# A graph network on one core: an unchecked scatter, ranks from signs, table steps one group later, small loads one stage earlier

## The chip, the cores and the metric

The kernel runs on one core of one Trainium2 chip. The metric is device microseconds of one execution, lower is better. The version before took 2892.84 us (median of 3 runs, 2889.46 to 2898.82).

## The reference

A graph of 3125 nodes with 64 features and 53125 edges (sorted by destination) goes through four layers, each with a residual and a layer norm:

```
x = norm(x + hops(x))        # 10 rounds: h = 0.9 * D^-1/2 A D^-1/2 h + 0.1 * x
x = norm(x + weighted(x))    # (1+eps) x + sum over edges (no self loops) of w * x[col]
x = norm(x + attention(x))   # 3 layers: a = sigmoid(relu([hx[dst],hx[src],attr] Wa1 + ba1) Wa2 + ba2)
                             #   msg = a * (hx[src] + relu(attr We1 + be1) We2 + be2); sum per dst, norm, relu, + h
x = norm(x + last(x))        # 3 propagations with normalised weights, each times two 64x64 matrices
```

## The kernel before, in words

Nodes lie in 25 blocks of 128, so an edge belongs to one of 625 buckets (destination block, source block). The fast path, which these inputs take, needs at most 128 edges in a bucket. It has stages, each one a block of all engines, one after the other:

1. `edges_in` and `count_edges` load the edges as 416 tiles of 128, split block and place, turn the fields so that an edge is a partition, and count the edges of each bucket and tile group. `key_rows` and `blk_rows` go to DRAM, where the next stage reads them back spread over the partitions.
2. `send_and_build`. First the rank loop, 16 chunks (`q`) of 26 tiles. SyncE loads the chunk's keys (1664 KB, two buffers) and, for the first four chunks, the blocks (`s.blks`, one buffer). VectorE compares all keys of a tile with each partition's key (`same_key`, line 2154), multiplies by the triangle `later` (2157), TensorE sums the columns against ones (2323), and VectorE makes slot numbers from it (2161 to 2177). GpSimd then sends each tile with one indirect DMA to `bucket_slots` in DRAM (2123), 416 in all; the padding edges have an index past the table and are dropped by a bounds check. After half chunks (13 tiles) GpSimd waits for the landing and raises `chunk_landed`.
   Then the build loop, 25 destination blocks of 7 units. SyncE loads a block's records (2108) once the half chunks that hold them have landed (`g.chunks`), two blocks ahead at most. VectorE, ScalarE and TensorE make one-hot matrices, counts and weights, which are stored to `hot_rows` and `weight_rows`. From block 23 on ScalarE waits for all 32 half chunks. VectorE and ScalarE run both loops in program order: ScalarE starts with the build only, VectorE starts it after the 16th chunk.
3. `hop_layer`, ten sweeps on TensorE over counts kept on the chip. SyncE is idle in it, except for the first 9 weight rows at its end.
4. `weighted_layer` (`row_sweeps` with `first=FirstSteps`): 25 rows of 1600 KB in a ring of 9. After the 9 that are there, SyncE first issues 56 small loads (`raw_loads`, 2752 to 2758) and only then the other 16 rows (2577), each when its slot is free. VectorE clears a diagonal block in each row (2647). Ahead of row 10 it runs `more_vector`, which needs the small loads and the records (`setup_recs`).
5. `attention`: 3 layers of 25 blocks of 7 groups (`q`). TensorE gathers group q (2984 to 2990), sums group q-3 (3004). In every second block of the loop it also turns the last finished pair of blocks (3015) at q = 4 and multiplies it by the next layer's tables (3020) at q = 5; ScalarE copies both results out at the same places of its own order. VectorE finishes that pair in its groups q = 2 and 3 (`norm`, parts 3 and 4, line 3255).
6. `last_layer_by_rows`: three sweeps over rows in a ring of 11, with a squared norm at the end.

The order of work on each engine is the program's; semaphores join the engines. The bounds check and the waits that matter stand in these lines:

```
for j in range(C2):                                     # GpSimd, after indexed >= q + 1
    nc.gpsimd.indirect_dma_start(out=g.bucket_slots[:, :], ..., bounds_check=last_row, oob_is_err=False)
since(sp, same_ready, q - 1)                            # SyncE, ahead of the load of keys q
act.wait_ge(chunk_landed, 2 * NCH)                      # ScalarE, in blocks 23 and 24
```

Of the kernel before, what the change touches and what calls it, by code (L numbers as in the profile page):

```python
# [14 lines left out]
D = 64  # L15
# [70 lines left out]
def edges_in(nc, g, S, tables, extra, prefix):  # L86

    R, NG, B = S.group_rows, S.groups, S.blocks
    with ExitStack() as ctx:
# [51 lines left out]
        def _(dve):  # L141
# [21 lines left out]
            ).then_inc(split, 1)  # L163
# [1803 lines left out]
class Send:  # L1967

    def __init__(self, S, sb):
# [4 lines left out]
        self.same = sb("same_key", [P, 2, C2, P], BF16)  # L1974
        self.ones = sb("ones", [P, 1], BF16)
# [7 lines left out]
        self.extra_f = sb("extra_f", [P, C2])  # L1983

# [20 lines left out]
def send_and_build(nc, g, S, edge_memory, counts_memory, rows_memory):  # L2005
# [13 lines left out]
    with ExitStack() as ctx:  # L2019
# [12 lines left out]
        key_col, later = weight_ps[:, 0, 0:T], weight_ps[:, 1, 0:P]  # L2032
# [8 lines left out]
        same_ready = sem("same_key_ready")  # L2041
        ranked = sem("ranked")
# [42 lines left out]
        def _(sp):  # L2085
            for q in range(NCH):
# [6 lines left out]
                since(sp, same_ready, q - 1)  # L2093
# [18 lines left out]
        def _(pool):  # L2112
            last_row = pool.to_reg(S.fast_tiles * P - 1)

# [4 lines left out]
            for q in range(NCH):  # L2119
                pool.wait_ge(indexed, q + 1)  # L2120
                for j in range(C2):
                    c = q * C2 + j
                    nc.gpsimd.indirect_dma_start(  # L2123
                        out=g.bucket_slots[:, :], out_offset=bass.IndirectOffsetOnAxis(ap=g.index[:, c:c + 1], axis=0),
                        in_=g.rec[:, c, :], in_offset=None, bounds_check=last_row, oob_is_err=False,
# [6 lines left out]
        def _(dve):  # L2132
            nc.vector.memset(g.x[:, B - 1, :], 0.0).then_inc(x_zeroed, 1)
            nc.vector.tensor_scalar(later, g.iota_free[:, :], g.iota_part[:, 0:1], None, ALU.is_gt).then_inc(own, 1)
            nc.vector.memset(s.ones[:, :], 1.0)
            nc.vector.scalar_tensor_tensor(out=key_col, in0=g.dst_blk[:, :], scalar=float(B), in1=g.src_blk[:, :],
                                           op0=ALU.mult, op1=ALU.add).then_inc(own, 1)
            nc.vector.tensor_scalar(s.to_extra[:, :], g.src_blk[:, :], -1.0, float(B), ALU.mult, ALU.add).then_inc(own, 1)
            dve.wait_ge(own, 3)
            nc.vector.tensor_scalar(s.off[:, :], key_col, 0.0, no_slot, ALU.is_lt, ALU.mult).then_inc(own, 1)  # L2140
# [5 lines left out]
            for q in range(NCH):  # L2146
                h = q % 2
                cols = slice(q * C2, (q + 1) * C2)
                if q < SETS:
# [4 lines left out]
                nc.vector.tensor_tensor(s.same[:, h, :, :], s.keys[:, h, :].rearrange("p (t e) -> p t e", e=P),  # L2154
                                        key_col[:, cols].unsqueeze(2).broadcast_to([P, C2, P]), ALU.is_equal).then_inc(same_ready, 1)
                dve.wait_ge(same_ready, q + 1)
                nc.vector.tensor_tensor(s.same[:, h, :, :], s.same[:, h, :, :], later.unsqueeze(1).broadcast_to([P, C2, P]),
# [152 lines left out]
        def _(pe):  # L2310
            for q in range(NCH):
# [9 lines left out]
                for j in range(C2):  # L2321
                    at = CH * B + j % CH
                    mm = nc.tensor.matmul(look_ps[h][:, j // CH, at:at + 1], s.same[:, h, j, :], s.ones[:, :], start=True, stop=True)
# [1436 lines left out]
```

## Time and profile before

| | us |
|---|---|
| median of 3 runs | 2892.84 |
| profiled execution, its own time | 2893.68 |
| its span | 2890.9 |
| TensorE busy | 2420.0 (84%) |
| VectorE busy | 2009.9 (70%) |
| ScalarE busy | 846.5 (29%) |
| GpSimd busy | 591.8 (20%) |

Times are microseconds from the start of the span. DMA-issuing instructions appear as SPq or ACTq rows and are not counted as busy. A row of the timeline gives start, duration, engine, line, operation, output and inputs, count, and in brackets the idle time ahead of it and what ended that. Several instructions can be merged in one row; its duration is then the whole stretch, or the sum.

### The profile page before, as it was taken

The page shows a single profiled execution, that of the slowest core. Times are in us where ns is not written, and L with a number is a line of the kernel's source. Part 1 is how long each engine was busy: PE and PEld are TensorE (multiplying, and loading weights), DVE is VectorE, ACT ScalarE, POOL GpSimd, SP SyncE. Part 2 cuts the span into 40 slices and gives each one's busy share as a digit, 9 for nine tenths or more (in the row PEclk, how much of TensorE's full clock was granted, in tenths as well). Part 3 has the DMA queues.
Part 4 walks back from the last instruction along what each step waited for, and adds up shares of the span by engine and source line. Part 5 has one row for each costly group of instructions (what it writes and reads, how often), then busy time and mean ns, then how long its engine had stood idle before and what let it go on. Part 6 is the DMA issues. An engine that isn't in the chain of part 4 may idle for free. (4 is left out here: it accounts for less than half of the span.)

```text
span 2890.9 us, 85185 instructions
## 1 busy us (share of the span) xinstructions
PE 2420.0 (84%) x31941; PEld 2169.1 (75%) x31942; DVE 2009.9 (70%) x5233; ACT 846.5 (29%) x2461; POOL 591.8 (20%) x1022
## 2 busy tenths in 40 slices
PE   1011888887999999977999999899998999977997
PEld 1011888886999999943899998899997999973443
DVE  6788999998434444352888888788887898973002
ACT  1000788786000000000433333333333333330001
POOL 0377777770000000000011112111111010010000
PEclk7555899999999999998899999999999999998998
DMA  1743666665000000265333334333332333319665
GB/s 52 216 166 111 204 224 222 222 225 188 2 2 2 2 2 2 106 248 253 128 116 134 112 128 176 109 134 110 130 133 82 135 134 134 133 55 404 291 254 202
DMA packets 119592, 410.66 MB, mean 142 GB/s; under 512 B 33180, under 2 KB 58584, under 8 KB 96984
## 3 DMA queue, kind: packets, MB, share of 16 engines
q1 hardware_dynamic: 49266, 314.32, 29.0%
q10 hardware_dynamic: 56806, 92.10, 8.9%
q0 software_dynamic: 13312, 1.30, 0.6%
q8 instruction: 151, 2.47, 0.4%
q14 instruction: 57, 0.47, 0.1%
HBM read 313.86 MB, written 93.79 MB: 141 GB/s over the span
## 5 line engine op out<-in xcount | busy, mean ns | idle before, releaser
L3004 PE MATMUL e_z_ps<-e_weighted_hot,e_edge 128*128 128x128 f32 x3900 | 553.7, 284 | 29.9 <-PE e_edge_ps L2990 14.9
L3207 DVE TENSOR_SCALAR e_weighted_hot<-iota_free,att_dst_loc,e_attention 128x128 f32<-128x128 f32 x1950 | 563.8, 351 | 0.8 <-ACT e_attention L3082 0.7
L2984 PE MATMUL e_edge_ps<-e_node_parts,e_hot_in 128*128 128x128 bf16 (+1 forms) x5850 | 539.2, 220 | 11.2 <-POOLq L3173 10.3
L3004 PEld LDWEIGHTS e_z_ps<-e_weighted_hot,e_edge 128*128 128x128 f32 x3900 | 479.3, 193 | 41.3 <-issue 22.9
L2987 PE MATMUL e_edge_ps<-e_node_parts,e_hot_in 128*128 (+1 forms) x5850 | 489.7, 193 | 0.0
L2123 POOL DMA_INDIRECT bucket_slots<-sent_rec,sent_index x416 | 408.7, 982 | 229.9 <-issue 124.3
L2984 PEld LDWEIGHTS e_edge_ps<-e_node_parts,e_hot_in 128*128 128x128 bf16 x5850 | 395.0, 99 | 21.6 <-POOLq L3173 11.7
L3079 ACT COPY e_edge<-e_edge_ps 128x256 f32<-128x256 f32 (+1 forms) x525 | 187.6, 357 | 716.8 <-DVE e_scored L3194 643.3
L2987 PEld LDWEIGHTS e_edge_ps<-e_node_parts,e_hot_in 128*128 128x128 bf16 x5850 | 356.5, 98 | 0.0
L3194 DVE SCALAR_TENSOR_TENSOR e_scored<-e_edge_ps,att_wa 128x256 f32<-128x256 f32 (+1 forms) x525 | 211.0, 402 | 79.4 <-PE e_edge_ps L2990 70.7
L2499 DVE TENSOR_REDUCE fast_hop_total<-chip_hop_ps 128x320 f32<-128x960 f32 x50 | 57.9, 1157 | 297.9 <-PE chip_hop_ps L2430 297.9
L3199 DVE TENSOR_REDUCE e_logit<-e_scored 128x4 f32<-128x256 f32 (+1 forms) x525 | 210.4, 401 | 46.8
L2430 PE MATMUL chip_hop_ps<-fast_parts_even,first_rows 128*128 128x192 bf16 x2250 | 195.0, 251 | 24.7 <-DVE fast_parts_even L2448 12.7
L2430 PEld LDWEIGHTS chip_hop_ps<-fast_parts_even,first_rows 128*128 128x128 bf16 x2250 | 191.6, 100 | 28.0 <-issue 15.2
L3080 ACT ACTIVATE e_edge<-e_edge_ps 128x256 f32<-128x256 f32 (+1 forms) x525 | 196.6, 374 | 0.0
L2990 PE MATMUL e_edge_ps<-att_w_attr,e_attr_in 128*128 128x128 bf16 x1950 | 195.7, 220 | 0.0
L2233 DVE TENSOR_TENSOR build_hots<-build_held_ps,build_recs 128x1024 bf16<-128x1024 f32 x150 | 182.5, 1216 | 14.7 <-PE build_weight_ps L2365 14.5
L2365 PE MATMUL build_weight_ps<-build_src_w,build_dst_f 128*128 128x128 f32 x1200 | 185.1, 301 | 4.3 <-ACT build_dst_f L2288 3.6
L2430 PE MATMUL chip_hop_ps<-fast_parts_odd,first_rows 128*128 128x192 bf16 x2250 | 186.4, 246 | 0.0
L2430 PEld LDWEIGHTS chip_hop_ps<-fast_parts_odd,first_rows 128*128 128x128 bf16 x2250 | 185.7, 98 | 0.0
L3147 POOL TENSOR_TENSOR e_newton<-e_inv 128x2 f32<-128x2 f32 (+1 forms) x117 | 23.0, 196 | 776.0 <-DVE e_inv L3240 760.8
L2724 ACT ACTIVATE setup_root<-setup_var 128x5 f32<-128x5 f32 x5 | 1.0, 208 | 564.0 <-DVE setup_var L2791 564.0
(347 smaller groups left out, 3621.6 us busy)
## 6 DMA issues: line engine op xcount, KB each, us to landing
e_hot_in<-hot_rows SPq DMA_DIRECT2D x75, 1664.0 KB, 6.5
last_rows<-weight_rows SPq DMA_DIRECT2D x32, 1600.0 KB, 16.1
first_rows<-weight_rows SPq DMA_DIRECT2D x25, 1600.0 KB, 20.2
hot_rows<-build_hot_out ACTq DMA_DIRECT2D x150, 256.0 KB
weight_rows<-build_w_out ACTq DMA_DIRECT2D x150, 256.0 KB
last_early_rows<-weight_rows SPq DMA_DIRECT2D x21, 1600.0 KB, 17.5
send_keys<-key_rows SPq DMA_DIRECT2D x16, 1664.0 KB, 6.8
e_attr_in<-attr_cols SPq DMA_DIRECT2D x75, 224.0 KB, 6.9
```

The source lines that it names most:

```text
L2123: nc.gpsimd.indirect_dma_start(out=g.bucket_slots[:, :], out_offset=bass.IndirectOffsetOnAxis(ap=g.index[:, c:c + 1], axis=0), in_=g.rec[: ...
L2365: mm = nc.tensor.matmul(weight_ps[:, u % 2, to * P:(to + 1) * P], dst_at(b, of)[:, t, :], src_at(b, of)[:, t, :], start=(k == 0), stop=(k ...
L2430: mm = nc.tensor.matmul(ps[:, place(m + (p + q) % 2 * 8)], counts.at(q * G + m, k * P, (k + 1) * P), parts[p][:, k, :, :].rearrange("p t d ...
L2984: nc.tensor.matmul(place[:, D:3 * D], hot_at(r, 0, j), of(j if j < B else b, k, slice(D, 3 * D)), start=(t % 2 == 0 and k == 0), stop=Fals ...
L2987: nc.tensor.matmul(place[:, D:2 * D], hot_at(r, 1, j), of(b, k, slice(0, D)), start=False, stop=False, skip_group_check=True)
L2990: mm = nc.tensor.matmul(edge_ps[:, s, t, 0:2 * D], attr_in[:, r, q * P:(q + 1) * P], w.attr[:, t, l, :], start=False, stop=(t % 2 == 1), s ...
L3004: mm = nc.tensor.matmul(z_ps[:, r, 0:P], edge[:, q, t, :], weighted[:, q, t, :], start=(q == 0 and t == 0), stop=(4 * q + t == J - 1))
L3079: nc.scalar.copy(edge[:, q, 0:k, 0:D], edge_ps[:, s, 0:k, 2 * D:3 * D])
L3080: nc.scalar.activation(edge[:, q, 0:k, D:2 * D], edge_ps[:, s, 0:k, 0:D], ACT.Relu).then_inc(edge_done, 1)
L3194: nc.vector.scalar_tensor_tensor(out=scored[:, s, 0:k, :], in0=edge_ps[:, s, 0:k, D:2 * D], scalar=0.0, in1=w.wa2[:, l, :].unsqueeze(1).br ...
L3199: nc.vector.tensor_reduce(logit[:, q, 0:k], scored[:, s, 0:k, :], AX.X, ALU.add).then_inc(scored_done, 1)
L3207: ins = nc.vector.tensor_scalar(weighted[:, q, t, :], g.iota_free[:, :], w.dst_loc[:, bass.ds(tile, 1)], att[:, q, t:t + 1], ALU.is_equal, ...
```

## The change

Six edits in one. (a) The keys sent to DRAM are multiplied by 128 and the place in the tile is added. (b) In the rank loop the second VectorE pass is gone; ScalarE makes the sign of key minus own place (26 activations a chunk, each with a per-partition bias), VectorE one comparison with the next key, and TensorE sums both with columns 0.5 and -1. (c) The indirect DMAs have no bounds check; padding edges go to 128 spare rows behind the table. (d) The 56 small loads are issued by SyncE at the start of the hop layer, into memory of their own that VectorE zeroes there. (e) In the attention loops turn and table steps stand at q = 5 and 6 for q = 4 and 5. (f) The last layer's squares use a free buffer (`scaled[1]`) for one of their own.

```diff
@@ edges_in (only for the fast path)
+                nc.vector.scalar_tensor_tensor(out=key_f[:, :, :], in0=key_f[:, :, :], scalar=float(P),
+                                               in1=g.iota_free[0:R, :].unsqueeze(1).broadcast_to([R, NG, P]),
+                                               op0=ALU.mult, op1=ALU.add).then_inc(split, 1)
@@ send_and_build, SyncE
-                since(sp, same_ready, q - 1)
+                since(sp, lower_ready, q - 1)
+                since(sp, order_ready, q - 1)
@@ GpSimd
-                        out=g.bucket_slots[:, :], ...
-                        in_=g.rec[:, c, :], in_offset=None, bounds_check=last_row, oob_is_err=False,
+                        out=g.bucket_rows[:, :], ...
+                        in_=g.rec[:, c, :], in_offset=None,
@@ VectorE, ahead of the rank loop
+            nc.vector.tensor_scalar(s.negative[:, :], key_col, -float(P), g.iota_part[:, 0:1], ALU.mult, ALU.subtract).then_inc(places_ready, 1)
+            nc.vector.tensor_scalar(next_key, key_col, float(P), float(P), ALU.mult, ALU.add).then_inc(places_ready, 1)
@@ VectorE, rank loop
-                nc.vector.tensor_tensor(s.same[:, h, :, :], <keys>, <key_col>, ALU.is_equal).then_inc(same_ready, 1)
-                dve.wait_ge(same_ready, q + 1)
-                nc.vector.tensor_tensor(s.same[:, h, :, :], s.same[:, h, :, :], <later>, ALU.mult).then_inc(ranked, 1)
+                nc.vector.tensor_tensor(s.lower[:, h, :, :], <keys>, <next_key>, ALU.is_ge).then_inc(lower_ready, 1)
@@ ScalarE, ahead of the build
+            act.wait_ge(places_ready, 2)
+            for q in range(NCH):
+                act.wait_ge(keys_in[q % 2], q // 2 * 16 + 16)
+                since(act, looked, q - 1)
+                for j in range(C2):
+                    sign = nc.scalar.activation(s.order[:, q % 2, j, :], s.keys[:, q % 2, j * P:(j + 1) * P], ACT.Sign,
+                                                bias=s.negative[:, q * C2 + j:q * C2 + j + 1])
+                sign.then_inc(order_ready, 1)
@@ TensorE, rank loop
-                pe.wait_ge(ranked, q + 1)
+                pe.wait_ge(lower_ready, q + 1)
+                pe.wait_ge(order_ready, q + 1)
                 for j in range(C2):
-                    mm = nc.tensor.matmul(<out>, s.same[:, h, j, :], s.ones[:, :], start=True, stop=True)
+                    nc.tensor.matmul(<out>, s.lower[:, h, j, :], s.count[:, 0:1], start=True, stop=False)
+                    mm = nc.tensor.matmul(<out>, s.order[:, h, j, :], s.count[:, 1:2], start=False, stop=True)
@@ hop_layer: SyncE and VectorE, at the start
+            g.raw.loads(sp)
+            nc.vector.memset(g.raw.raw[:, :, :], 0.0).then_inc(g.raw.zeroed, 1)
@@ row_sweeps, SyncE
-                if first and n == ring:
-                    first.raw_loads(sp)
@@ attention, TensorE and ScalarE alike
-                    if q in (4, 5) and not fixed and r == (l + 1) % 2 and l < L - 1:
-                        (turn_later if q == 4 else tables_later)(l, i - 1)
+                    if q in (5, 6) and not fixed and r == (l + 1) % 2 and l < L - 1:
+                        (turn_later if q == 5 else tables_later)(l, i - 1)
```

Names in angle brackets stand for the same views as before.

## Rows read from the trace of the kernel before

**Rows 1.** Windows: us, then busy us (count) of each engine, granted clock, DMA share.

```profile
109.00:262.00 153.00, 22.48 (x702) 20.76 (x702) 134.23 (x147) 0.00 (x0) 116.99 (x117) 0.50 0.56 183
450.00:640.00 190.00, 164.39 (x2167) 154.28 (x2163) 180.60 (x326) 155.39 (x287) 144.61 (x149) 0.93 0.67 224
```

**Rows 2.** Timeline of one chunk of the rank loop.

```profile
173.03 3.62 DVE L2154 TENSOR_TENSOR send_same_key<-send_keys,build_weight_ps 128x3328 bf16<-128x3328 f32 x1
176.68 3.62 DVE L2157 TENSOR_TENSOR send_same_key<-send_same_key,build_weight_ps 128x3328 bf16<-128x3328 bf16 x1
180.36 0.85 PE L2323 MATMUL build_turn_ps<-send_ones,send_same_key 128*128 128x1 bf16 x26 [9.42 <-DVE send_same_key L2157]
...
183.92 0.19 DVE L2177 TENSOR_TENSOR sent_index<-send_row_f,send_extra_f 128x26 uint32<-128x26 f32 x1
184.15 3.62 DVE L2154 TENSOR_TENSOR send_same_key<-send_keys,build_weight_ps 128x3328 bf16<-128x3328 f32 x1
```

**Rows 3.** Timeline of the stages' start and the first chunks.

```profile
26.71 0.69 DVE L160 SCALAR_TENSOR_TENSOR key_f<-dst_blk_f,src_blk_f 104x512 f32<-104x512 f32 x1
...
93.33 1.95 DVE L2151 TENSOR_SCALAR send_hot_turned<-send_blks,iota_of_group 128x3328 bf16<-128x3328 f32 x1 [7.35 <-DMA send_blks<-blk_rows]
...
112.00 0.42 SPq L2095 DMA_DIRECT2D send_keys<-key_rows  x1
...
124.51 3.62 DVE L2154 TENSOR_TENSOR send_same_key<-send_keys,build_weight_ps 128x3328 bf16<-128x3328 f32 x1 [1.05 <-DMA send_keys<-key_rows]
```

**Rows 4.** Timeline, ScalarE: a table load, two copies in a row, a copy, a biased activation.

```profile
36.42 1.28 ACT L1874 ACT_TABLE_LOAD   x1 [36.42 <-PEq L89]
...
38.17 0.21 ACT L1877 COPY of_all_groups<-ident 32x32 f32<-32x32 f32 x1
38.29 0.21 ACT L1879 COPY of_groups_ahead<-ident 32x32 f32<-32x32 f32 x1
...
1480.02 0.27 ACT L3087 COPY e_sums_turned<-e_z_ps 128x128 f32<-128x128 f32 x1
...
1482.25 0.30 ACT L3082 ACTIVATE e_attention<-e_logit,att_ba 128x4 f32<-128x4 f32 x1
```

**Rows 5.** The scatter: the tile view (ns min/median/max, first and last start), then the timeline.

```profile
L2123 POOL DMA_INDIRECT bucket_slots<-sent_rec,sent_index x416: 971/972/2745, 108.5 to 643.4; - x139
...
112.86 0.97 POOL L2123 DMA_INDIRECT bucket_slots<-sent_rec,sent_index  x1 [0.30 <-issue]
```

**Rows 6.** Timeline, VectorE: first operation of build blocks 0, 22, 23; the stage's end.

```profile
286.64 0.21 DVE L2201 COPY build_held_ps<-build_recs 128x26 f32<-128x26 f32 x1
...
653.21 0.20 DVE L2201 COPY build_held_ps<-build_recs 128x26 f32<-128x26 f32 x1
...
669.01 0.20 DVE L2201 COPY build_held_ps<-build_recs 128x26 f32<-128x26 f32 x1
...
702.09 0.24 DVE L2245 TENSOR_REDUCE degrees<-build_deg_ps 128x25 f32<-128x75 f32 x1 [0.71 <-PE build_weight_ps L2365]
```

**Rows 7.** Timeline of the weighted layer: small loads, row loads, first products, last rows cleared.

```profile
1255.65 0.31 SPq L2755 DMA_DIRECT2D setup_raw<-in_L_gnn_b_e_dram  x1
...
1274.53 44.69 SPq L2577 DMA_DIRECT2D first_rows<-weight_rows  x16
...
1262.72 7.43 PE L2603 MATMUL by_weight_acc<-first_rows,fast_x 128*64 128x128 f32 x28 [11.02 <-DVE first_rows L2647]
...
1343.10 0.29 DVE L2647 TENSOR_TENSOR first_rows<-first_rows,off_diagonal 128x128 f32<-128x128 f32 x1 [3.54 <-DMA first_rows<-weight_rows]
1346.91 0.29 DVE L2647 TENSOR_TENSOR first_rows<-first_rows,off_diagonal 128x128 f32<-128x128 f32 x1 [3.52 <-DMA first_rows<-weight_rows]
```

**Rows 8.** Attention: a turn and table step of the loop, then all waits for the pair.

```profile
1484.11 0.38 PE L3015 MATMUL e_node_ps<-ident,e_h_pair 128*64 128x128 f32 x2 [0.37 <-DVE e_h_pair L3255]
...
1486.54 0.82 PE L3020 MATMUL e_node_ps<-att_w_table,e_h_turned 65*128 65x192 f32 x4
...
  DVE e_h_pair L3255: 23.3, 26
```

More of the change, by code:

```diff
@@ L1983, in __init__ @@
         self.extra_f = sb("extra_f", [P, C2])
+        self.spare = sb("spare_row", [P, 1])
 class Counts:
@@ L2031, in send_and_build @@
         look_ps = [turn_ps.bitcast(F32), count_ps]
-        key_col, later = weight_ps[:, 0, 0:T], weight_ps[:, 1, 0:P]
+        next_key, key_col = weight_ps[:, 0, 0:T], weight_ps[:, 1, 0:T]
         iota = held_ps[:, 0:P]
@@ L2153, in _ @@
                 since(dve, looked, q - 1)
[L2154 to L2158 removed]
+                dve.wait_ge(places_ready, 2)
+                nc.vector.tensor_tensor(s.lower[:, h, :, :], s.keys[:, h, :].rearrange("p (t e) -> p t e", e=P),
+                                        next_key[:, cols].unsqueeze(2).broadcast_to([P, C2, P]), ALU.is_ge).then_inc(lower_ready, 1)
                 dve.wait_ge(looked, q + 1)
@@ L2176, in _ @@
                 dve.wait_ge(steps_done, q * NS + 5)
-                nc.vector.tensor_tensor(g.index[:, cols], s.row_f[:, :], s.extra_f[:, :], ALU.add).then_inc(indexed, 1)
+                nc.vector.scalar_tensor_tensor(out=g.index[:, cols], in0=s.row_f[:, :], scalar=s.spare[:, 0:1], in1=s.extra_f[:, :],
+                                               op0=ALU.min, op1=ALU.add).then_inc(indexed, 1)
                 dve.wait_ge(indexed, q + 1)
@@ L2679, in __init__, with loads @@
         self.dst_loc = sb("dst_loc", [P, S.fast_tiles])
+class RawWeights:
+    def __init__(self, nc, g, S, ctx, right):
+        self.g, self.S = g, S
+        self.raw = right("setup_raw", [P, S.layers, P])
+        self.zeroed = ctx.enter_context(semaphore(nc, "setup_zeroed"))
+        self.raw_in = ctx.enter_context(semaphore(nc, "setup_raw_in"))
+    def loads(self, sp):
+        g, raw, L = self.g, self.raw, self.S.layers
+        sp.wait_ge(self.zeroed, 1)
+        for j in range(4):
+            for cols, of, bias in ((slice(0, D), g.W_e1, g.b_e1), (slice(D, P), g.Wa1[:, 2 * D:2 * D + 3, :], g.ba1)):
+                sp.dma_start(raw[32 * j:32 * j + 3, :, cols], bias.unsqueeze(0).broadcast_to([3, L, D])).then_inc(self.raw_in, 16)
+                for c in range(6):
+                    at = 32 * j + 3 + 3 * c
+                    sp.dma_start(raw[at:at + 3, :, cols], of.rearrange("l e d -> e l d")).then_inc(self.raw_in, 16)
 class FirstSteps:
@@ L2748, in load_records @@
                       g.bucket_slots[:, :].rearrange("(p t) f -> p (t f)", p=P)).then_inc(self.recs_in, 16)
-    def raw_loads(self, sp):
-        g, raw, L = self.g, self.raw, self.S.layers
-        sp.wait_ge(self.zeroed, 1)
-        for j in range(4):
-            for cols, of, bias in ((slice(0, D), g.W_e1, g.b_e1), (slice(D, P), g.Wa1[:, 2 * D:2 * D + 3, :], g.ba1)):
-                sp.dma_start(raw[32 * j:32 * j + 3, :, cols], bias.unsqueeze(0).broadcast_to([3, L, D])).then_inc(self.raw_in, 16)
-                for c in range(6):
-                    at = 32 * j + 3 + 3 * c
-                    sp.dma_start(raw[at:at + 3, :, cols], of.rearrange("l e d -> e l d")).then_inc(self.raw_in, 16)
     def turn_weights(self, pe, bank):
@@ L3116, in body @@
                         (turned_later if q == 2 else table_later)(l - 1, PAIRS - 2)
-                    if q in (4, 5) and not fixed and r == (l + 1) % 2 and l < L - 1:
-                        (turned_later if q == 4 else table_later)(l, i - 1)
+                    if q in (5, 6) and not fixed and r == (l + 1) % 2 and l < L - 1:
+                        (turned_later if q == 5 else table_later)(l, i - 1)
             def high_part(p):
```

49 lines of the change are left out of this document (26 added, 23 removed).

## The prediction, made before the changed kernel ran

> **What bounds the kernel now.** I read the page's slices first (which engine is full when), then windows over the stages that the change touches, then the timeline inside them. In the rank loop VectorE is busy 134 of 153 us, ScalarE does nothing, TensorE idles at a clock of 0.50 [rows 1]. So the loop is a chain: compare, mask, TensorE sums, VectorE indexes, next chunk. One chunk takes 184.15 - 173.03 = 11.1 us [rows 2]. The build that follows is also VectorE's: 180.6 of 190 us [rows 1]; its 25 blocks run from 286.64 to 702.09, about 16.6 us each [rows 6]. The scatter runs beside both, from 108.5 to 643.4, one transfer every 1.28 us (0.97 plus 0.30 of issue) [rows 5]; it delays nothing now, since block 23, the first one that needs all of it, starts at 669.0 [rows 6]. The weighted layer waits for its rows: late in it one lands every 3.81 us and VectorE waits 3.5 us for each [rows 7]. Attention is TensorE's, with VectorE close behind.
>
> **Rank loop (a, b).** Removed: one pass of 3.65 us a chunk (start to start) [rows 2]. Added on the path: 26 more matmuls, 0.85 us at the low clock [rows 2]. The two index steps that change form stay one operation each. Chunk after: 11.1 - 3.65 + 0.85 = 8.3 us, a gain of 2.8.
>
> ScalarE must keep up. No Sign with a bias column over 128 columns is in the trace. Nearest: an activation with a bias column takes 0.30 at 4 columns, a copy 0.27 at 128 and 0.21 at 32, and of two copies in a row the second starts 0.12 after the first, an overlap of 0.09 [rows 4]. So 0.30 plus some 0.08 for the columns minus 0.09: 0.29 each, 7.5 us for 26. Bounds: 0.18 (the copy's 0.27 less the overlap), 4.7 us; and 0.38 with no overlap, 9.9 us. I take 7.5: the row with the bias column is the nearest. That is under 8.3, and ScalarE may run a chunk ahead, so it is hidden, with 0.8 us to spare; without that cover each chunk costs what ScalarE takes.
>
> The Trainium skill ("ScalarE: Activation LUTs", What ACT_TABLE_LOAD costs) puts an ACTIVATE with a bias column at 280 ns plus 0.833 ns a column, with some 93 ns of overlap: 0.29 us here, 7.6 us a chunk, which would leave the sum as it is. It also says that a switch to another table set costs about 2.7 us with its drain, twice the bare load row; by that the first chunk would come 1.4 us later still.
>
> The first four chunks are another matter, as they wait for loads. In chunk 0 the keys are there at 97.9 (97.2 plus 0.7 for the extra key operation, as long as the one in [rows 3]). ScalarE ends at 97.9 + 1.3 (a table load, [rows 4]) + 7.5 = 106.7, later than VectorE's 101.5, and with 52 matmuls the first index comes about 3 us later than now; the scatter starts at 111.5 for 108.5. In chunks 1 to 3 the keys bind: those of chunk 2 are issued at 112.0 and used at 124.5, 12.5 us behind a load of blocks [rows 3], and they can only be issued after the chunk before has freed the single block buffer. Following the same 12.5 us through, chunks 2 and 3 are ready at 139.6 and 151.4, chunk 4 starts at 151.4 where it now starts at 150.9. So four chunks lose 0.5 us, twelve gain 2.8 each: the loop ends 33.5 us earlier. Keys of later chunks need some 7 us and have more than that. The two new set-up operations on 416 columns lie in VectorE's 7.35 us wait [rows 3]; without that cover they would cost 1.2. The low bound of ScalarE's cost takes the loss of the first chunks away: then 41; with the high bound (9.9 a chunk) the gain is 12 x 1.2 less 5 in the first chunks, some 9.
>
> **Scatter (c), and what is late next.** The build starts 33.5 us earlier, its block 23 at 635.5. From the destinations of the inputs, block 22 needs 409 tiles (31 half chunks) and block 23 all. If a transfer still takes 1.28 us, tile 409 goes out at about 636 and the last at 646. With 3 to 4 us for landing and loading the records, block 22 starts at 640 instead of 619.7, and block 23 at 656. Then only 13 us of the 33.5 are left. All 33.5 are kept if tile 409 is 20 us earlier, which is 0.05 us off each 1.28. The trace has no unchecked transfer. Bounds: nothing off; and the 0.30 of issue off, of which 0.05 would already be enough. The check is per edge, 128 in a transfer, inside the 0.97; it need only be a twentieth of that. I take "more than 0.05 off", without being able to fix it from a row. Spare rows are hit by 123 edges of one tile, nothing in time. So 33.5.
>
> **Small loads (d).** SyncE's 56 issues fill 1255.65 to 1274.53 and only then the 16 rows are asked for [rows 7]. The first slot is free when the first pair of products ends, 1262.72 + 7.43 = 1270.2. Loads then go out back to back, so the chain of rows starts 4.3 us earlier and, being bound by its transfers (3.81 a row), ends 4.3 earlier. What could be late next: VectorE's step ahead of row 10, which needs the records, asked for on ScalarE's queue at the same time as now; products from row 10 on then start nearly as now, and need 5.6 us a pair against 7.7 for two transfers, so the transfers still end last. In the hop layer the 56 issues (19 us) lie beside 540 us of an otherwise idle queue. The zeroing of 0.4 us moves from one path to another and cancels. Gain 4.3; bounds 0 and 5.
>
> **Attention (e).** TensorE waits for the pair 23.3 us in 26 steps [rows 8]. But the four steps at the layers' joints, which hold the long waits, don't move. The 22 in the loops (11 in each of two layers) wait 0.37 us each [rows 8]. One group later the pair has been ready for 2 us: 22 x 0.37 = 8.1 us. The table step then stands behind group 6, which has 2 tiles for 4; ScalarE's copy of the turned pair must fit in about 2 us, and by the rows' spacing it does by a few tenths. If not, 0.3 comes back each time. I take 8; bounds 0 and 12. GpSimd's splitting starts a group later and has a block's time until it is needed.
>
> **Buffer (f).** The same operations on the same sizes, its old reader two sweeps back: nothing.
>
> **Sum.** 33.5 + 4.3 + 8 = 46 off the profiled execution's 2893.7 (2890.9 of span and 2.8 around it): 2848. The median is 0.8 below that execution, which I leave out: 2848.
>
> **Rivals.**
> 1. *The scatter keeps its pace and becomes the bound.* For: the cadence is so even (971 to 972 ns, rows 5) that it may be a fixed cost, with the 0.30 outside the descriptor work. Against: a check is work. 13 + 4.3 + 8 = 25, so 2868.
> 2. *ScalarE sets the rank loop.* For: 26 small activations with bias columns, only 0.8 us to spare. Against: the overlap that the copies show. With 9.9 us a chunk 9 + 4 + 8 = 21, so 2872; a milder 8.8 us would cost 6 and give 2854.
> 3. *Slower.* The unchecked form takes another way through GpSimd's software and is slower per transfer. As the scatter would already be the bound at today's pace, every 0.01 us more costs 4.1 us; the 25 us of rival 1 are eaten at 0.06 more, and at 0.10 more the time is 2909. For: only that the form isn't in the trace. Against: it has less to do.
> 4. *Ranks much faster than I say* (ScalarE at its low bound): 41 + 4 + 8 = 53, so 2840, or 2836 with attention at its bound.
>
> **Chances.** The forecast, within some 7 us: 0.50. Rival 1, with paces between: 0.20. Rival 2: 0.10. Rival 3: 0.05. Rival 4: 0.13. The rest 0.02. The range runs from 2832, rival 4 with a little more, to 2876, past rivals 1 and 2. A measurement here can tell about 0.3%, 9 us, from no change. All cases but the third are beyond that: faster 0.93, same 0.03, slower 0.04.
>
> **What would show it.** Right: chunks of 8.3 us from the fifth on; line 2123 at under 1.23 us from start to start; the first build block at about 253 and block 23 at 635; the first row load of the weighted layer near 1270 less the shift; no idle ahead of line 3015 in the loops. Wrong: VectorE's first operation of blocks 22 and 23 behind a wait for records; TensorE in the rank loop waiting for the signs; a wait ahead of line 3020. The forecast is wrong as a whole if the build doesn't move with the rank loop.

## The result, and the profile after

The changed kernel takes **2853.1 us** (median of 4 runs, 2850.35 to 2856.36) for 2891.79 of the kernel before in the same session: a ratio of 0.9863, 95% interval 0.9842 to 0.9884. A second time, later, it took 2853.52, ratio 0.9856 (0.9837 to 0.9876). Forecast: 2848, range 2832 to 2876. The total is near, but two of its four terms are wrong, and a gain of 6.5 us that stands nowhere in the forecast fills part of the gap: that the total is within 5 us is luck in part.

The profiled execution has a span of 2853.8 (2890.9 before). Its stages against [rows 6 to 8]:

| | before | after | change of the stage | forecast |
|---|---|---|---|---|
| first operation of build block 0 | 286.64 | 254.79 | -31.9 | -33.5 |
| from there to block 24 | 398.2 | 408.5 | +10.4 | 0 |
| block 24 to VectorE's last sum of the hop stage | 567.0 | 560.4 | -6.5 | 0 |
| from there to the first fold of the weighted layer | 103.0 | 103.2 | +0.2 | -4.3 |
| attention, from that fold on | 1248.6 | 1238.8 | -9.8 | -8 |
| last layer, to the end | 287.6 | 288.1 | +0.5 | 0 |

**Rank loop.** Timeline (start, duration, engine, line, operation): ScalarE and TensorE in chunk 0, TensorE in chunk 3, VectorE's start of chunk 4, then VectorE in a later chunk and TensorE in the next. These answer to [rows 2, 3].

```profile
98.25 7.70 ACT L2299 ACTIVATE send_order_of_edges<-send_keys,send_negative_place 128x128 bf16<-128x128 f32 x26 [36.00 <-DMA send_keys<-key_rows]
...
106.09 0.16 PE L2344 MATMUL build_turn_ps<-send_rank_columns,send_lower_key 128*128 128x1 bf16 x1 [9.05 <-ACT send_order_of_edges L2299]
...
149.02 0.16 PE L2344 MATMUL build_count_ps<-send_rank_columns,send_lower_key 128*128 128x1 bf16 x1 [4.52 <-ACT send_order_of_edges L2299]
...
153.49 3.62 DVE L2166 TENSOR_TENSOR send_lower_key<-send_keys,build_weight_ps 128x3328 bf16<-128x3328 f32 x1
...
169.88 3.62 DVE L2166 TENSOR_TENSOR send_lower_key<-send_keys,build_weight_ps 128x3328 bf16<-128x3328 f32 x1
175.14 0.90 DVE L2170 TENSOR_TENSOR send_picked<-build_turn_ps,src_hot 128x325 f32<-128x325 f32 x2 [1.64 <-PE build_turn_ps L2345]
177.77 0.25 DVE L2188 SCALAR_TENSOR_TENSOR sent_index<-send_row_f,send_spare_row,send_extra_f 128x26 uint32<-128x26 f32 x1
178.05 3.62 DVE L2166 TENSOR_TENSOR send_lower_key<-send_keys,build_weight_ps 128x3328 bf16<-128x3328 f32 x1
...
181.73 0.18 PE L2344 MATMUL build_count_ps<-send_rank_columns,send_lower_key 128*128 128x1 bf16 x1 [5.83 <-DVE send_lower_key L2166]
```

A chunk is 178.05 - 169.88 = 8.17 us for 11.1. The signs take 7.70 a chunk, 0.296 each, and from the fifth chunk on they are hidden: TensorE was released by VectorE in 11 of those 12 chunks, as at 181.73. In each of the first four chunks it waits for the signs, until 106.09, 118.19, 137.09 and 149.02, and chunk 4 starts at 153.49, where the kernel before had it at 150.75.

**Scatter and build.** First the tile view of `bucket_slots` from 600 us on (ns min/median/max, first and last start): the last 33 transfers and SyncE's last three loads of records, those of blocks 22, 23 and 24. Then the whole scatter's row, then the timeline with VectorE's first operation of blocks 22, 23 and 24. They answer to [rows 5, 6].

```profile
L2131 POOL DMA_INDIRECT bucket_slots<-sent_rec,sent_index x33: 954/958/962, 600.0 to 640.4; - x33
L2118 SPq DMA_DIRECT2D build_recs<-bucket_slots x3: 319/319/320, 626.2 to 645.7; - x3
```

```profile
L2131 POOL DMA_INDIRECT bucket_slots<-sent_rec,sent_index x416: 954/958/2740, 110.8 to 640.4; - x139
```

```profile
628.17 0.21 DVE L2213 COPY build_held_ps<-build_recs 128x26 f32<-128x26 f32 x1 [6.16 <-DMA build_recs<-bucket_slots]
646.70 0.21 DVE L2213 COPY build_held_ps<-build_recs 128x26 f32<-128x26 f32 x1 [1.54 <-DMA build_recs<-bucket_slots]
663.33 0.20 DVE L2213 COPY build_held_ps<-build_recs 128x26 f32<-128x26 f32 x1
```

The mean step is (640.4 - 110.8) / 415 = 1.276 us, for (643.4 - 108.5) / 415 = 1.289 before. The unchecked transfer saves 0.013 us, a hundredth. Blocks 22 and 23 wait for their records, 7.7 us in the two brackets, and of the 31.9 us that the build starts earlier 21.5 are left at block 24 (the other 2.7 us of the loss are not put down to a wait here). A second execution of the same kernel shows which of the two sets the end. VectorE came to block 22 at 612.9 there, 9 us sooner than in the first, and stood 14.2 us, and yet block 24 began at 662.31, only 1.0 us earlier:

```profile
627.07 0.21 DVE L2213 COPY build_held_ps<-build_recs 128x26 f32<-128x26 f32 x1 [14.21 <-DMA build_recs<-bucket_slots]
```

**Hop stage.** TensorE's timeline at the turns of its loop of five: before, then after. In the kernel before each of the four turns has a second break, after 18 products.

```profile
929.92 1.65 PE L2430 MATMUL chip_hop_ps<-fast_parts_even,first_rows 128*128 128x192 bf16 x18 [2.15 <-DVE fast_hop_total L2499]
933.09 35.80 PE L2430 MATMUL chip_hop_ps<-fast_parts_even,first_rows 128*128 128x192 bf16 x432 [1.52 <-issue]
1037.11 2.43 PE L2430 MATMUL chip_hop_ps<-fast_parts_even,first_rows 128*128 128x192 bf16 x18 [2.22 <-issue]
1040.40 37.82 PE L2430 MATMUL chip_hop_ps<-fast_parts_even,first_rows 128*128 128x192 bf16 x432 [0.86 <-issue]
```

```profile
908.87 37.29 PE L2453 MATMUL chip_hop_ps<-fast_parts_even,first_rows 128*128 128x192 bf16 x450 [2.55 <-issue]
1014.64 37.28 PE L2453 MATMUL chip_hop_ps<-fast_parts_even,first_rows 128*128 128x192 bf16 x450 [2.48 <-issue]
```

The first 450 products of a turn take 37.3 us when nothing breaks them and the clock holds, and 39.0 to 41.1 in the four turns of the kernel before. Part of that is the clock: the granted clock is 1.00 from 926 to 967 us, where the turn takes 1.65 + 1.52 + 35.80 = 39.0, and 0.92 from 1034 to 1078, where it takes 2.43 + 0.86 + 37.82 = 41.1. No edit touches this loop.

**Weighted layer.** Small loads gone, the rows are asked for 7.6 us after the first products (1241.82, 1234.2) and not 11.8 [rows 7]. But see the records and TensorE (timeline; the landing time is from the tile view of `setup_recs`):

```profile
1234.19 7.61 PE L2625 MATMUL by_weight_acc<-first_rows,fast_x 128*64 128x128 f32 x28 [10.53 <-DVE first_rows L2669]
1241.82 58.79 SPq L2599 DMA_DIRECT2D first_rows<-weight_rows  x16
1246.08 0.48 ACTq L2786 DMA_DIRECT2D setup_recs<-bucket_slots  x1
1270.14 0.75 DVE L2843 COPY att_dst_loc<-setup_recs 128x650 f32<-128x650 f32 x1 [18.32 <-DMA setup_recs<-bucket_slots]
1280.30 1.30 DVE L2669 TENSOR_TENSOR first_rows<-first_rows,off_diagonal 128x128 f32<-128x128 f32 x6
1280.94 45.69 PE L2625 MATMUL by_weight_acc<-first_rows,fast_x 128*64 128x128 f32 x210 [16.28 <-DVE first_rows L2669]
1315.79 0.29 DVE L2669 TENSOR_TENSOR first_rows<-first_rows,off_diagonal 128x128 f32<-128x128 f32 x1 [3.54 <-DMA first_rows<-weight_rows]
```

The records land 24.0 us after their issue, now 4.3 us behind the first of the 16 rows; before, the two were issued together, at 1274.5 and 1274.6, and the records took 14.4. TensorE stands 16.3 us, then works 45.7 us without one wait to the end of the products: it ends last, not the rows, whose last one was there at 1315.8.

**Attention.** TensorE's waits over the stage: us, times, longest. They answer to [rows 8].

```profile
PE e_z_ps L3031 <- PE e_edge_ps L3017: 21.3, 71, 0.3
PE e_node_ps L3042 <- DVE e_h_pair L3282: 12.7, 4, 4.7
PE e_z_ps L3031 <- DVE e_weighted_hot L3234: 7.3, 3, 5.7
PE e_node_ps L3047 <- ACT e_h_turned L3119: 0.7, 2, 0.3
```

The 22 short waits for the pair are gone (23.3 us in 26 to 12.7 in 4), and with them 21 waits for VectorE's `e_weighted_hot` (14.0 in 24 before); short waits for `e_edge_ps` came in their place (14.9 in 50 before). Sum: -10.6 - 6.7 + 6.4 = -10.9. The copy of the turned pair fits, 0.7 us in 2 as before.

### The profile page after: what moved, and what is told of

Read it like the earlier page. It is cut to its first block and busy times, and to the rows that moved or that the text cites. A ratio compares the mean times of both kernels' runs of the same rounds, so it can differ in the third digit from the quotient of the medians.

```text
span 2853.8 us, 86480 instructions
## 1 busy us (share of the span) xinstructions
PE 2426.7 (85%) x32357; PEld 2184.2 (77%) x32358; DVE 1936.2 (68%) x5221; ACT 970.8 (34%) x2877; POOL 588.8 (21%) x1022
## 5 line engine op out<-in xcount | busy, mean ns | idle before, releaser
L3011 PE MATMUL e_edge_ps<-e_node_parts,e_hot_in 128*128 128x128 bf16 (+1 forms) x5850 | 541.2, 220 | 11.4 <-POOLq L3200 10.4
L3234 DVE TENSOR_SCALAR e_weighted_hot<-iota_free,att_dst_loc,e_attention 128x128 f32<-128x128 f32 x1950 | 547.0, 342 | 1.3 <-ACT e_attention L3109 0.9
L2245 DVE TENSOR_TENSOR build_hots<-build_held_ps,build_recs 128x1024 bf16<-128x1024 f32 x150 | 182.5, 1217 | 16.4 <-PE build_weight_ps L2387 16.4
```

The lines of the kernel that those rows point to most:

```text
L3011: nc.tensor.matmul(place[:, D:3 * D], hot_at(r, 0, j), of(j if j < B else b, k, slice(D, 3 * D)), start=(t % 2 == 0 and k == 0), stop=Fals ...
L3234: ins = nc.vector.tensor_scalar(weighted[:, q, t, :], g.iota_free[:, :], w.dst_loc[:, bass.ds(tile, 1)], att[:, q, t:t + 1], ALU.is_equal, ...
```

## The experiments

Each was timed beside the kernel before on the same chip, and each ratio is to that. The stages of all are in the table behind them.

**e1: the check back.**

```diff
-                        in_=g.rec[:, c, :], in_offset=None,
+                        in_=g.rec[:, c, :], in_offset=None, bounds_check=last_row, oob_is_err=False,
```

> The changed kernel with the bounds check back on every transfer (limit at the last spare row, so nothing is dropped). Theory A, from the changed kernel's trace: the check costs 0.013 us of a transfer's 1.289, and the scatter is what the last build blocks wait for. Then the last transfer starts at about 646 for 640.4, block 23 at about 652 for 646.7, and the time is 5 to 6 us more, 2859 for 2853. Theory B, the prediction's: the check is worth more than 0.05 us and something else slows the unchecked form; then 20 us more, 2873. Theory C: the 0.013 belongs to the place or the other load, not to the check: pace unchanged, same time within 1 us.

Measured: 2857.85 us, ratio 0.9872 (0.9858 to 0.9886). The scatter's row:

```profile
L2133 POOL DMA_INDIRECT bucket_slots<-sent_rec,sent_index x416: 972/974/2749, 110.5 to 646.7; - x139
```

Step 1.292, last transfer 6.3 us later, block 24 at 669.1 for 663.3. Theory A: the check costs 0.016 us a transfer, and nearly all that it delays the scatter by arrives at block 24 (5.8 us). In the medians 4 to 5 of these show, 1 us less than the theory asked for; where the rest goes is not shown.

**e2: edit (c) alone, on the kernel before.**

```diff
-                        out=g.bucket_slots[:, :], ...
-                        in_=g.rec[:, c, :], in_offset=None, bounds_check=last_row, oob_is_err=False,
+                        out=g.bucket_rows[:, :], ...
+                        in_=g.rec[:, c, :], in_offset=None,
```

> The kernel before with edit (c) alone: no bounds check, padding edges in the 128 spare rows. Theory A (in the kernel before the scatter is hidden): the pace goes to 1.276 us, the last transfer starts at about 638 for 643.4, no build block moves, and the time is that of the kernel before within 1 us, 2891. Theory B: the unchecked form takes less from VectorE, which builds beside it: blocks shorter than 16.8 us and a time 3 us or more lower. TensorE's code is that of the kernel before, so the short breaks 18 matmuls after each turn of the hop loop (0.4 to 1.5 us) should stay.

Measured: 2895.99 us against 2895.09, ratio 1.0003 (0.9995 to 1.0012). The last transfer starts at 638.9 for 643.4, and no block of the build comes earlier (block 24 starts at 691.2 for 684.8 in the profiled execution, which at 2904.42 us is the slowest of the 12). Theory A. Alone (c) is worth nothing; behind (b) it is worth what the scatter's end is worth, 4 to 5 us by e1.

**e3: edit (e) undone.**

```diff
-                    if q in (5, 6) and not fixed and r == (l + 1) % 2 and l < L - 1:
+                    if q in (4, 5) and not fixed and r == (l + 1) % 2 and l < L - 1:
```

The line behind it changes with it, and so do the same two in ScalarE's order.

> The changed kernel with edit (e) undone: turn and table steps at q = 4 and 5 again. Theory A: the attention stage gets back all that it gained, 9.8 us, most of it the 22 waits of some 0.37 us for the pair; the waits for e_h_pair are 26 again with some 23 us; time 2863. Theory B: the waits only account for 8 of it and moved waits (for e_z_ps) belong to something else: 8 us or less, 2859 to 2861. Theory C: the stage's gain is chance from one execution to another: under 3 us.

Measured: 2867.29 us, ratio 0.9906 (0.9892 to 0.992), 12 to 14 us over the changed kernel. The waits are back:

```profile
PE e_node_ps L3042 <- DVE e_h_pair L3282: 22.4, 26, 4.7
PE e_z_ps L3031 <- DVE e_weighted_hot L3234: 14.2, 25, 5.7
```

More than theory A's 9.8. Over all profiled executions of this study attention is 1250.4 us with the steps at q = 4 and 5 (4 executions, 1248.6 to 1252.4) and 1237.7 with q = 5 and 6 (10 executions, 1235.9 to 1239.6): the edit is worth 12.7.

**e4: edit (d) undone.**

```diff
             for n, (b, s, after, at) in enumerate(loads):
+                if first and n == ring:
+                    g.raw.loads(sp)
```

> The changed kernel with edit (d) undone: SyncE issues the 56 small loads in the weighted layer again, ahead of its 16 rows. Theory A: the rows' 4.2 us are not on the path that ends last in the changed kernel; the records are, since they land 24.0 us after their issue when rows 9 on are in flight already, and 14.4 when these come later. Then the records land near 14 us again, TensorE's wait ahead of row 10 shrinks from 16.3 to some 7 us, and the time is the same within 1 us. Theory B, the prediction's: the rows end last, and the time is 4.3 us more, 2857.5.

Measured: 2851.87 us, ratio 0.9854 (0.984 to 0.9868), not slower. VectorE's wait for the records, from the tile view of `setup_recs`:

```profile
L2844 DVE COPY att_dst_loc<-setup_recs x1: 767/767/767, 1261.9 to 1261.9; 128x650 f32<-128x650 f32 x1
its engine sat idle before it (us, times) until:
  DMA setup_recs<-bucket_slots: 6.9, 1
```

6.9 us where the changed kernel waits 18.3, and the layer takes 91.8 us from first products to first fold, for 92.7 and 90.5 in the two executions of the changed kernel. Theory A: (d) as it stands gives nothing.

**e5: the records first.**

```diff
+                first.load_records(act)
                 first.roots_and_loads(act)
-                first.load_records(act)
```

> The changed kernel with one move: ScalarE's queue issues the load of the records (setup_recs) at the start of the weighted layer, ahead of its own small loads, 22 us earlier than now. Theory A (the records, landing 24.0 us after their issue, are what ate the small loads' gain): VectorE no longer waits at dst_loc, TensorE's 16.3 us wait ahead of row 10 is gone, the rows' transfers end last again and end 4 us earlier than in the kernel before; the time is 3 to 5 us less than the changed kernel's. Theory B: the records take the rows' place in the DMA engines, the first rows land later, and the gain is under 1 us.

Measured: 2846.66 us, ratio 0.9833 (0.9817 to 0.9849), 6.9 less than the changed kernel in the same session. TensorE's timeline late in the layer:

```profile
1280.86 5.59 PE L2625 MATMUL by_weight_acc<-first_rows,fast_x 128*64 128x128 f32 x28 [1.80 <-DVE first_rows L2669]
1288.53 5.59 PE L2625 MATMUL by_weight_acc<-first_rows,fast_x 128*64 128x128 f32 x28 [2.08 <-DVE first_rows L2669]
1296.23 5.59 PE L2625 MATMUL by_weight_acc<-first_rows,fast_x 128*64 128x128 f32 x28 [2.11 <-DVE first_rows L2669]
```

The records land 7.6 us after their issue, VectorE doesn't wait, and TensorE is back on the rows, one pair every 7.7 us. The layer takes 84.6 us. Theory A, and 2 us above the top of what it asked for.

**e6: the keys of chunk 0 ahead of its blocks.**

```diff
+            load_keys(0)
             for q in range(NCH):
                 if q < SETS:
...
+                if q:
+                    load_keys(q)
```

`load_keys` is the load of a chunk's keys with its two waits, as it stood at the end of the loop. VectorE's comparison of chunk 0 stands ahead of its one-hot pass as well.

> The changed kernel with the keys of chunk 0 loaded ahead of the blocks of chunk 0, and VectorE's comparison of that chunk ahead of its one-hot pass. Theory A (the scatter sets the end of the build, so only its start counts): signs start some 5 us earlier, first transfer at about 106 for 110.8, last one at about 636 for 640.4; the build starts up to 4 us later, as the single block buffer is freed later, and yet block 23 starts 3 to 5 us earlier, and the time is 3 to 5 us less than the changed kernel's. Theory B (VectorE and the build set the end): the time follows the build's start and is 0 to 4 us more.

Measured: 2845.08 us, ratio 0.983 (0.9814 to 0.9847), 8.4 less than the changed kernel. Tile views of the transfers and of VectorE's first operation in the blocks:

```profile
L2136 POOL DMA_INDIRECT bucket_slots<-sent_rec,sent_index x416: 957/962/2457, 105.8 to 635.8; - x139
```

```profile
L2223 DVE COPY build_held_ps<-build_recs x25: 198/201/206, 258.0 to 656.9; 128x26 f32<-128x26 f32 x25
```

The build starts 3 to 4 us later (258.0 for 254.8 and 254.0) and its block 24 comes 5.4 to 6.4 us earlier (656.9 for 663.3 and 662.3). Theory A in its mechanism: once the rank loop is short, the start of the scatter counts, not that of the build. The 8.4 us are 3 more than its top. Some 2 us of the profile lie in the hop loop (530.2 for 532.0 and 532.3), which this edit doesn't touch and which differs as much between executions of other kernels; the rest is not located.

**e7: the kernel before with a longer TensorE stream.**

```diff
+                pe.wait_ge(hot_ready, min(q + 1, SETS))
                 for j in range(C2):
-                    mm = nc.tensor.matmul(<out>, s.same[:, h, j, :], s.ones[:, :], start=True, stop=True)
+                    for _ in range(2):
+                        mm = nc.tensor.matmul(<out>, s.same[:, h, j, :], s.ones[:, :], start=True, stop=True)
```

> The kernel before with each of the 416 one-column sums of the rank loop issued twice (the second writes the same again) and one more wait a chunk on TensorE: its instruction stream ahead of the hop loop is as much longer as in the changed kernel, and nothing else changes. Theory A (the hop stage's 6.5 us come from where the loop's code lies, and the break comes from instruction loading): the rank loop is 0.85 us a chunk longer, 13 to 14 us in all, and the build as much later, but the hop stage is 532 us for 538.9 from its first to its last product, with no break 18 matmuls after each turn; the time is 7 us more than before. Theory B (the hop's gain comes from something else in the change, such as SyncE's small loads or the memory of the squares): the breaks stay, and the time is 13 to 14 us more.

Measured: 2895.33 us against 2894.22, ratio 0.9999 (0.9988 to 1.001). The build starts 8.8 us later (295.4). From the fifth chunk on a chunk takes 11.78 us for 11.12, 0.66 more and not 0.85; the first four, which wait for loads, lose 0.7 together. The hop stage starts 11.0 later, and there:

```profile
939.43 37.28 PE L2432 MATMUL chip_hop_ps<-fast_parts_even,first_rows 128*128 128x192 bf16 x450 [2.39 <-issue]
1044.97 37.29 PE L2432 MATMUL chip_hop_ps<-fast_parts_even,first_rows 128*128 128x192 bf16 x450 [2.26 <-issue]
1150.57 37.29 PE L2432 MATMUL chip_hop_ps<-fast_parts_even,first_rows 128*128 128x192 bf16 x450 [2.31 <-issue]
```

The second break is gone, and the hop loop is 529.7 us for 538.6: 8.9 us, with no edit of (a) to (f) in this kernel. Theory A for the break. Its time, 7 us more, is missed, as the added sums cost 8.8 us and not 13 to 14: the two effects cancel.

**e8: e5 and e6 together.**

```diff
+            load_keys(0)
...
+                first.load_records(act)
                 first.roots_and_loads(act)
-                first.load_records(act)
```

> The changed kernel with both moves of e5 and e6: records loaded first in the weighted layer, keys of chunk 0 loaded first in the rank stage. Theory A (two bounds in different stages, so they add): 6.9 us and 8.4 us less by the medians, 13 to 15 us less than the changed kernel, some 2839. Theory B: part of the one is the other's or chance, and it is 7 to 10 us less, 2844 to 2846.

Measured: **2840.0 us**, ratio 0.9812 (0.9796 to 0.9829), the fastest kernel of the study: 13 us under the changed kernel, 53.8 under the one before. Theory A: two bounds in two stages, and the gains add. In the build 0.6 us are left of the waits for records in this execution; the same build waits 4.4 us in e6 and 4.1 in e10, so the scatter's end and VectorE's are now within a few microseconds.

**e9: e8 with earlier marks.**

```diff
-                    if c % CH == 5 and c >= CH:
+                    if c % CH == 2 and c >= CH:
```

> e8 with GpSimd waiting for the landing of a half chunk after 3 transfers of the next one, for 6. Theory A (block 22 waits 4.4 us in e6 for a mark that is only looked at 6 transfers, 7.6 us, after the half chunk's last one): the mark comes up to 3.8 us earlier, the wait of block 22 is under 1 us, VectorE's chain sets the end, and the time is 3 to 4 us less than e8's. Theory B (a transfer takes more than 3.8 us to land): GpSimd stalls at each of 32 marks, the pace goes from 1.276 to 1.3 us or more, and the time is more than e8's.

Measured: 2844.33 us, ratio 0.9832 (0.9815 to 0.9849), 4.3 over e8. GpSimd's waits for the landing, first in e8, then in e9:

```profile
POOL bucket_slots L2136 <- DMA bucket_slots<-sent_rec,sent_index: 1.5, 5, 0.3
```

```profile
POOL bucket_slots L2136 <- DMA bucket_slots<-sent_rec,sent_index: 10.3, 9, 3.6
```

Theory B in its sign: step 1.290, last transfer 641.3 for 634.3. Not at each of 32 marks, though, but in 9. My theory A rested on a wrong reading: the mark for block 22 was never late. In the changed kernel transfer 408, ahead of the mark in program order, starts near 631.6, but SyncE loads block 22's records at 626.2 (its row is above), 2.2 us after the start of transfer 402, the last of the half chunk (13 transfers of 1.262 us ahead of the last, 640.4 - 16.4 = 624.0). By the profile's times the wait is over and the mark raised while transfers ahead of it are still to come.

**e10: e8 without (d).**

```diff
-            g.raw.loads(sp)
...
+                if first and n == ring:
+                    g.raw.loads(sp)
```

> e8 with edit (d) undone: the 56 small loads are issued in the weighted layer again, ahead of its 16 rows. Theory A (with the records early the rows' transfers end last, and only now the small loads' place counts): the rows of the weighted layer are asked for some 4 us later relative to the first products, and the time is 3.5 to 4.5 us more than e8's. Theory B (TensorE's products end last there, the rows have slack): the same as e8 within 1 us.

Measured: 2843.87 us, ratio 0.9824 (0.9807 to 0.984), 3.9 over e8. The weighted layer takes 87.4 us for 85.0, and 1.9 us more lie in the hop loop, where the first 450 products of two turns take 38.9 and 38.7 us for 37.3; the changed kernel with (d) has such turns too, so this is not put down to (d). The time is what theory A asked for, but of the small loads' 4.3 us the stage shows about 2.4, and only once the records are early.

**e11: (a) and (b) undone, the rest as changed.**

```diff
-                nc.vector.tensor_tensor(s.lower[:, h, :, :], <keys>, <next_key>, ALU.is_ge).then_inc(lower_ready, 1)
+                nc.vector.tensor_tensor(s.same[:, h, :, :], <keys>, <key_col>, ALU.is_equal).then_inc(same_ready, 1)
+                dve.wait_ge(same_ready, q + 1)
+                nc.vector.tensor_tensor(s.same[:, h, :, :], s.same[:, h, :, :], <later>, ALU.mult).then_inc(ranked, 1)
```

> The changed kernel with (a) and (b) undone: the two VectorE passes and 26 sums a chunk of before, no signs, all else as changed. Theory A (the parts add as the other runs gave them: (c) and (f) nothing, (d) at most 1 us, (e) 12 us): the first block starts near 287, the last near 685, the hop loop has its breaks again, as TensorE's stream ahead of it is the old one, and the time is 12 us under the kernel before, 2880 to 2882. Theory B (the hop stage's gain belongs to the small loads in it or to its new memory, not to TensorE's longer stream): no breaks, and 7 us less than that, 2873 to 2875.

Measured: 2883.23 us (2870.21 to 2888.17), ratio 0.9961 (0.9945 to 0.9976). 8.8 under the kernel before, for 12: (e) gives its 12 (9.0 in the two profiles), but the weighted layer took 95.5 us, 3.5 more than before, with the records 26.6 us under way. The first block starts at 287.5, as said, and block 24 at 674.8, 10 us sooner than said. The breaks of the hop loop are back:

```profile
921.24 2.21 PE L2432 MATMUL chip_hop_ps<-fast_parts_even,first_rows 128*128 128x192 bf16 x18 [2.63 <-issue]
924.17 38.11 PE L2432 MATMUL chip_hop_ps<-fast_parts_even,first_rows 128*128 128x192 bf16 x432 [0.72 <-issue]
```

By the breaks it is theory A again. Its time, 2880 to 2882, is missed by 1 us; with runs 18 us apart the time alone would not decide. (a) and (b) together are worth 2883.2 - 2853.3 = 30 us, of which some 7 lie in the hop loop.

Stages of the profiled executions, us ("stream" is TensorE's ahead of the hop loop; "hop" from the first product's start to the last one's; "weighted" from first products to first fold):

| | stream | block 0 | last transfer | block 24 | hop | weighted | attention |
|---|---|---|---|---|---|---|---|
| before | old | 286.6 | 643.4 | 684.8 | 538.6 | 92.0 | 1248.6 |
| e2 | old | 290.4 | 638.9 | 691.2 | 541.5 | 92.5 | 1249.5 |
| e11 | old | 287.5 | 638.3 | 674.8 | 538.7 | 95.5 | 1239.6 |
| e7 | long | 295.4 | 644.4 | 695.8 | 529.7 | 91.9 | 1251.2 |
| after | long | 254.8 | 640.4 | 663.3 | 532.0 | 92.7 | 1238.8 |
| after, again | long | 254.0 | 639.5 | 662.3 | 532.3 | 90.5 | 1237.7 |
| e1 | long | 255.9 | 646.7 | 669.1 | 530.9 | 90.3 | 1237.9 |
| e3 | long | 254.5 | 641.2 | 663.1 | 530.1 | 92.8 | 1252.4 |
| e4 | long | 255.7 | 640.4 | 663.6 | 530.0 | 91.8 | 1237.5 |
| e5 | long | 254.0 | 641.1 | 662.4 | 531.0 | 84.6 | 1236.5 |
| e6 | long | 258.0 | 635.8 | 656.9 | 530.2 | 92.8 | 1238.3 |
| e8 | long | 258.7 | 634.3 | 657.2 | 531.0 | 85.0 | 1237.8 |
| e9 | long | 258.3 | 641.3 | 664.3 | 530.1 | 84.6 | 1235.9 |
| e10 | long | 258.2 | 634.9 | 657.6 | 532.9 | 87.4 | 1236.8 |

## Why the prediction was right, and where it was not

**Right: the rank loop.** Chunks of 8.17 us for 8.3 forecast; signs of 7.70 a chunk for 7.5, hidden, with 0.5 to spare; scatter's start at 110.8 for 111.5; build at 254.8 for 253. The table load that I put ahead of chunk 0 didn't come: the last one ahead of the signs is at 37.5, where the kernel before has it too, so the 1.3 us fell away; the keys were there 0.35 us later than I had said (98.25 for 97.9). By an estimate from the figures of the Trainium skill ("ScalarE: Activation LUTs", What ACT_TABLE_LOAD costs) such an activation behind another takes 0.29 us; the trace agrees, with 0.296. No run here shows the switch of table sets that the prediction cites from the same section.

**Missed in it: the first four chunks.** "So four chunks lose 0.5 us" let the keys alone bind chunks 1 to 3. The signs start only when the keys are there and take 7.70 us, longer than VectorE's 3.62, so TensorE waited for them in all four, which the prediction had named as a mark of being wrong, and chunk 4 started 2.7 us later than before (1.5 in the second execution). The other twelve gained 2.88 each, so 34.6 - 2.7 = 31.9 for 33.5 (the prediction's own figures, 12 x 2.8 - 0.5, give 33.1). The times given for the keys of chunks 2 and 3 (139.6 and 151.4) are also about a chunk too late: the trace has 129.25 and 141.17.

**Wrong: "I take 'more than 0.05 off'" for the unchecked transfer.** This term was mis-sized, and no row had carried it: it measured 0.013 (and 0.016 in e1). The argument was that a check is work for each of 128 edges and so must be worth a twentieth. The even 971 to 972 ns of [rows 5] spoke for rival 1, and rival 1 is what happened: blocks 22 and 23 wait for records, the sign that the prediction had named for it. Of its 33.5 us the rank term kept 21.5. Rival 1 itself had left 13, as it let transfer 409 start before block 22's records could be loaded; in the trace they are loaded 5 us before that (626.2), and block 22 began at 628.2, not at 640. So the 13 us of rival 1 were too few, and its total, 2868, too high by 15, though its mechanism is the one that came.

**Wrong: "the transfers still end last", 4.3 us for the small loads.** The rows were asked for 4.2 us earlier, as said, but the prediction kept the records' landing where it was ("products from row 10 on then start nearly as now"). The load of the records is issued behind the first rows now and went from 14.4 to 24.0 us (7.6 ahead of them, e5), TensorE started on row 10 after 16.3 us of waiting and had 45.7 us of products left, more than the rows needed. e4 and e5 show it from both sides: without (d) nothing is lost, and with the records early the layer shrinks from 92.7 to 84.6, of which e10 gives (d) 2.4.

**Right in cause, small in size: attention.** 22 x 0.37 = 8.1 was the waits for the pair alone. A late start of the turn had also made `e_weighted_hot` late behind it, 6.7 us in 21 waits, partly paid back by `e_edge_ps`. The edit measures 9.8 in the two profiles and 12.7 over all executions, which is above the upper bound of 12.

**Missing: the hop stage.** 6.5 us of the profile's 37.1 come from a loop that no edit touches. e7 shows the cause as far as a run can: a longer stream of TensorE instructions ahead of the loop is enough to remove the break after 18 products at each turn, and e11 brings it back with the old stream. That the break is the loading of the loop's code is argued, not shown: it is put down to issue, no engine and no semaphore releases TensorE there, and the only DMA packets around a turn (2 from 819 to 827 us of the kernel before) are those of the instruction queue. But the changed kernel, which has no such break, has 2 of these packets around its turn as well (798 to 804 us), so the packets alone don't decide it.

**Right: (f) and (c) alone, nothing** (287.6 and 288.1 us for the last layer; e2).

By terms: 21.5 + 6.5 - 0.2 + 9.8 - 0.5 = 37.1, where the forecast had 33.5 + 4.3 + 8 = 46. Two errors of 12 and 4 us on one side, and 8 us of gains too small or not seen on the other: the forecast held for the rank loop and the attention stage, and its total also by luck.

## What to carry to other kernels

- When a chain is shortened beside a queue that keeps its pace, write down at which item the two meet and what the queue's *start* depends on: here 0.016 us a transfer was worth 4 to 5 us (e1), and one pair of loads in another order as much again and more (e6).
- Moving transfers earlier can push back what is issued after them on another queue: the records here, from 14.4 to 24.0 us. Ask of each load behind them who waits for it; here a single load of records ate the gain, and moving that load was worth 7 us.
- Compare all stages, also those that an edit doesn't touch: the hop loop gained 6 to 9 us by the longer code ahead of it, and that is to be taken off before an edit is credited.

## What the runs showed of the hardware that I had not expected

- The bounds check of an indirect DMA of 128 records of 24 bytes costs 0.014 us in the duration (958 for 972 ns) and 0.013 to 0.016 in the step of 1.28 from one transfer to the next.
- 26 further one-column products a chunk cost 0.66 us (e7, with one more wait), not the 0.85 that the first 26 take from start to end.
- A wait behind indirect DMAs in GpSimd's program can be over some 5 us before the last transfer ahead of it starts, by the profile's times; put 3 transfers closer (e9), such waits make the engine stand 10.3 us in all, for 1.5 in e8.
- The pace of the build went with TensorE's granted clock, though VectorE is its busiest engine. Windows of 100 us in the kernel before, then in e11 (busy us and count of PE, PEld, DVE, ACT, POOL, then granted clock, DMA share, GB/s):

```profile
302.00:402.00 100.00, 87.25 (x1121) 82.28 (x1120) 93.20 (x168) 80.91 (x149) 76.16 (x79) 0.90 0.66 220
```

```profile
302.00:402.00 100.00, 84.94 (x1177) 78.49 (x1177) 98.00 (x182) 84.37 (x157) 75.92 (x80) 1.00 0.69 234
```

From 300 to 600 us the granted clock is 0.91 in the one and 0.97 in the other, VectorE waits 11.6 us for TensorE's `build_weight_ps` and 3.6, and from block 0 to block 24 the one takes 398.2 us and the other 387.3. The two executions of the changed kernel, which differ in nothing else, go the same way: 0.93 and 11.0 us, then 0.95 and 6.2. That fits block 24 at 674.8 in e11's profile, and it may be why its runs lie 18 us apart; that the clock is the whole of it is not shown.
